# Finer semaphore waits in a gated linear-attention layer, and layer-norm moments taken one layer earlier, in a twelve-layer kernel

### Which function is being tuned?

```python
x = x + 0.5 * _L0_ffn_ref(_layernorm(x), ...)   # x: (4, 256, 512) f32
x = x + _L0_attn_ref(_layernorm(x), ...)        # softmax layer, 32 heads of 16, 8 kv heads, causal, rope
x = x + 0.5 * _L0_ffn_ref(_layernorm(x), ...)
x = x + 0.5 * _L1_ffn_ref(_layernorm(x), ...)
x = x + _L1_attn_ref(_layernorm(x), ...)        # gated layer, 32 heads of 128, 8 kv heads
x = x + 0.5 * _L1_ffn_ref(_layernorm(x), ...)
x = x + 0.5 * _L2_ffn_ref(_layernorm(x), ...)
x = x + _L2_attn_ref(_layernorm(x), ...)        # softmax layer, 32 kv heads
x = x + 0.5 * _L2_ffn_ref(_layernorm(x), ...)
x = x + 0.5 * _L3_ffn_ref(_layernorm(x), ...)
x = x + _L3_attn_ref(_layernorm(x), ...)        # softmax layer, causal, rope, 32 kv heads
x = x + 0.5 * _L3_ffn_ref(_layernorm(x), ...)
...
# the gated layer, per 128-row chunk of a sequence
scores = jnp.einsum('bhnid,bhnjd->bhnij', qc, kc)
y_intra = jnp.einsum('bhnij,bhnjd->bhnid', scores * decay, xc)
...
rms = jnp.sqrt(jnp.mean(jnp.square(y), axis=-1, keepdims=True) + RMS_EPS)
y = y / rms * gnorm_w
gate = (hidden_states @ Wg.T).reshape(B, L, H, D)
y = y * (gate * jax.nn.sigmoid(gate))
```

### Which lines change?

In the gated layer the gates of heads 0 and 1 wait for the first Ln eviction only and those of heads 2 and 3 for the second, and `rk` is counted twice: after the rotated keys, and after the copies of the values, which only the third score matmul waits for. The moments of items 1 and 2 of a softmax layer are taken in the layer before, ahead of its last residual addition; those of item 3 move from slot -2 to -5, and the roots from slots -1 to 2 to slots -4 to -1. In the layers with fewer kv heads (`full` false) the first output band moves from slot 13 to 12, and the first weight slot from 20 to 22.

```diff
-                  ..., ("rk", 1), ...
+                  ..., ("rk", 2), ...
...
-WEIGHT_SLOTS = {20: 0, 32: 1, 49: 2, 66: 3}
+WEIGHT_SLOTS = {22: 0, 32: 1, 49: 2, 66: 3}
...
-        12: [("m", b, 2)] + [("r", b - 1, 0)] * c["full"],
-        13: [("r", b - 1, k) for k in range(2) if k == int(c["full"]) or (k and b == BATCH)],
+        12: [("m", b, 2), ("r", b - 1, 0)],
+        13: [("r", b - 1, 1)] * (c["full"] or b == BATCH),
...
+            def gather(l, nb):
+
+                if nb:
+                    E.to(l - 1, nb)
+                    E.need("res", 2)
+                else:
+                    E.to(l, 1)
+                    E.need("res", 0)
+                for t in range(TT):
+                    ins = dve.bn_stats(stats[:, t, :], x[:, 2 * nb + t, :])
+                E.link(ins)
+                for t in range(TT):
+                    ins = dve.bn_aggr(amv[:, max(nb - 1, 0), t, :], stats[:, t, :])
+                E.link(ins)
... (VectorE, l0f)
+                if LAYERS[l + 1] in SOFTMAX:
+                    gather(l + 1, 1)
+                    gather(l + 1, 2)
                 E.to(l, BATCH - 1)
                 add_res(BATCH - 1, (4, 5), scl[:, 3:4])
... (VectorE, ffn)
+                    if b == BATCH - 1 and l < len(LAYERS) - 1 and LAYERS[l + 1] in SOFTMAX:
+                        gather(l + 1, 1)
+                        gather(l + 1, 2)
+                        E.to(l, b)
                     add_res(b, (2 * pair_of(l, b), 2 * pair_of(l, b) + 1), 0.5)
... (VectorE, softmax; its own gather(nb) is taken out)
-                gathers = {-4: 1, -3: 2, -2: 3, 45: 0}
+                gathers = {-5: 3, 45: 0}
...
-                        gather(gathers[slot])
-                    if -1 <= slot < 3 or 46 <= slot < 50:
-                        roots(3 if slot < 3 else 1, (slot + 1) % 47 % 4)
+                        gather(l, gathers[slot])
+                    if -4 <= slot < 0 or 46 <= slot < 50:
+                        roots(3 if slot < 0 else 1, (slot + 4) % 50)
... (VectorE, gated layer)
-                        ins = rope(lk, PS[:, 2:3, 0:SEQ], 1)
+                        E.sig(rope(lk, PS[:, 2:3, 0:SEQ], 1), "rk", 1 if g % 2 == 0 else 2)
                         if g % 2 == 0:
-                            E.link(ins)
                             both = PS[:, 5, :].rearrange("p (t a d) -> p a t d", t=TT, a=2)
                             dve.tensor_copy(lv.rearrange("p (t d) -> p t d", t=TT), both[:, 0])
-                            ins = dve.tensor_copy(lvs[:, b, :].rearrange("p (t d) -> p t d", t=TT), both[:, 1])
-                        E.sig(ins, "rk")
+                            E.sig(dve.tensor_copy(lvs[:, b, :].rearrange("p (t d) -> p t d", t=TT), both[:, 1]), "rk")
... (TensorE, gated layer)
-                        E.need("lnb", 0)
-                        E.sig(wide(3, wg1, b), "pg")
+                        E.need("lnb", -1)
+                        wide(3, wg1, b, range(2))
+                        E.to(l, g * BATCH + b)
+                        E.need("lnb", 0)
+                        E.sig(wide(3, wg1, b, range(2, GH)), "pg")
...
                         for j, (bank, kt, qt) in enumerate(((0, 0, 0), (1, 1, 1), (5, 0, 1))):
+                            if j == 2:
+                                E.need("rk", 2)
```

More of the change, by code:

```diff
@@ L88, in _incs @@
     t["td"] = {s: (0, 2 * SOFTMAX[s]["turns"], 0) for s in soft}
-    for n, k in (("pq", 1), ("pk", 1), ("pg", 1), ("rq", 1), ("rk", 1), ("dex", 2), ("dsel", 1), ("ps", 3), ("mm", 3),
+    for n, k in (("pq", 1), ("pk", 1), ("pg", 1), ("rq", 1), ("rk", 2), ("dex", 2), ("dsel", 1), ("ps", 3), ("mm", 3),
                  ("py", 2), ("ge", 2), ("gl", 1), ("ge1", 1), ("gt", 2), ("sq", 2), ("sqh", 2), ("ql", 2), ("pss", 2), ("lnb", 2), ("rs", 2), ("zz", 2), ("ff", 2),
@@ L1416, in maxima @@
                         E.sig(dve.tensor_tensor(nm[:, o_ % 2, 1, :], nm[:, o_ % 2, 1, :], nm[:, o_ % 2, 2, :], ALU.min), "nm")
[L1418 to L1424, removed]
-                    E.link(ins)
-                    for t in range(TT):
-                        ins = dve.bn_aggr(amv[:, max(nb - 1, 0), t, :], stats[:, t, :])
-                    E.link(ins)
                 def roots(n, part):
```

### Where does the old version spend its time?

How to read it: one execution, slowest core, us unless ns; L and a number is a source line. 1 busy time by engine, 2 the same in 40 slices (tenths; PEclk the granted TensorE clock), 3 DMA queues, 4 the chain that set the end, 5 groups by cost and what they waited for, 6 DMA issues and landing times.

```text
span 2045.9 us, 37716 instructions
## 1 busy us (share of the span) xinstructions
PE 1888.4 (92%) x14840; PEld 1525.4 (75%) x14840; DVE 1334.2 (65%) x2554; ACT 1070.9 (52%) x1912; POOL 805.4 (39%) x1080
## 2 busy tenths in 40 slices
PE   5789987899999999999999999988999979899997
PEld 5667765887888878788888888766777757677775
DVE  6676782655677777778777776655656635766753
ACT  3434552644666656666666566632555534244543
POOL 6799992741243433443343425474000335000001
PEclk8978998988999999999999999999999989899999
DMA  3100000201121211211121111011000111000001
GB/s 113 32 2 2 3 3 8 73 11 34 42 63 52 62 43 52 63 52 63 47 66 54 52 58 57 21 60 54 2 2 2 42 33 42 1 3 2 3 3 42
DMA packets 45679, 72.49 MB, mean 35 GB/s; under 512 B 4768, under 2 KB 14112, under 8 KB 45504
## 3 DMA queue, kind: packets, MB, share of 16 engines
q1 hardware_dynamic: 35248, 52.05, 8.1%
q10 hardware_dynamic: 9776, 17.44, 3.0%
q0 software_dynamic: 480, 0.60, 0.1%
HBM read 67.44 MB, written 2.23 MB: 34 GB/s over the span
## 4 chain that ended last, share of the span: by engine, by line
PE 74%; DVE 8%; ACT 7%; issue 5%; POOL 3%; DMA 1%; ACTq 1%; POOLq 0%; DVEq 0%; SPq 0%
PE PS L1747 44%; PE PS L2133 4%; PE PS L2009 4%; PE PS L1897 4%; PE PS L1971 3%; PE PS L1953 3%; ACT fa L1186 2%; PE PS L1991 2%; DVE small L1411 1%; PE PS L2144 1%; PE PS L2147 1%; PE PS L2145 1%; PE PS L1763 1%; PE PS L1919 1%; ACT fa L1168 1%
## 5 line engine op out<-in xcount | busy, mean ns | idle before, releaser
L1747 PE MATMUL PS<-wC,xT 128*128 128x256 f32 (+2 forms) x1776 | 301.9, 325 | 10.1 <-DVE xT L1521 5.0
L1055 ACT ACTIVATE fa<-PS 128x384 f32<-128x384 f32 (+1 forms) x384 | 181.5, 526 | 229.4 <-PE PS L1974 227.8
L1747 PEld LDWEIGHTS PS<-wC,xT 128*128 128x128 f32 x1776 | 257.5, 198 | 35.2 <-issue 12.1
L1411 DVE TENSOR_REDUCE small<-PS 128x3 f32<-128x384 f32 (+1 forms) x384 | 213.3, 598 | 68.3 <-PE PS L1953 66.2
L1747 PE MATMUL PS<-wC 128*128 128x512 f32 x768 | 192.5, 406 | 0.0
L674 POOL CAST wC<-stage 128x512 fp32r<-128x512 f32 x94 | 62.0, 659 | 292.4 <-PE PS L1747 230.7
L1747 PEld LDWEIGHTS PS<-wC 128*128 128x128 f32 x768 | 144.2, 188 | 43.8 <-issue 13.6
L886 POOL TENSOR_TENSOR wC<-fa,wC 128x512 fp32r<-128x512 f32 x64 | 89.5, 1418 | 190.7 <-ACT wC L1177 190.7
L1747 PE MATMUL PS<-xT,wC 128*128 128x256 f32 x1152 | 148.6, 288 | 4.1 <-ACT fa L1168 4.1
L1747 PE MATMUL PS<-rt,wC 128*128 128x256 f32 x1152 | 147.2, 286 | 4.9 <-ACT fa L1168 4.9
L799 POOL TENSOR_SCALAR small<-small 128x2 f32<-128x2 f32 x34 | 7.6, 224 | 364.5 <-DVE small L1305 320.7
(11 more groups left out here) (279 smaller groups left out, 3999.8 us busy)
## 6 DMA issues: line engine op xcount, KB each, us to landing
fa<-scratch_G ACTq DMA_DIRECT2D x66, 256.0 KB, 4.2
stage<-in_w_l1a_q SPq DMA_DIRECT2D x32, 256.0 KB, 3.3
stage<-in_w_l1a_g SPq DMA_DIRECT2D x32, 256.0 KB, 2.9
stage<-in_w_l1a_o SPq DMA_DIRECT2D x32, 256.0 KB, 3.3
stage<-in_w_l1a_kv SPq DMA_DIRECT2D x17, 256.0 KB, 3.3
stage<-in_w_l2a SPq DMA_DIRECT2D x12, 256.0 KB, 2.7
stage<-in_w_l3a SPq DMA_DIRECT2D x12, 256.0 KB, 2.7
x<-in_x SPq DMA_DIRECT2D x4, 512.0 KB, 9.9
```

What stands on the lines that cost most here:

```text
L1055: E.sig(act.activation(V.pt[:, 2 * (i % 2) + j, 0:cols], PS[:, j, 0:cols], ACT.Exp, scale=c["scale"]), "pt")
L1411: E.sig(dve.tensor_reduce(nm[:, o_ % 2, 0:n, h:h + 1].rearrange("p t h -> p (t h)"), PS[:, 2 + j, 0:384 if c["causal"] else 512].rearrange ...
L1747: ins = pe.matmul(dst, a, b_, start=(i == 0 and not begun), stop=(i == len(terms) - 1), skip_group_check=True)
```

### What were the times without the change?

| | us |
|---|---|
| time, median of 3 runs | 2043.77 (2039.29 to 2043.8) |
| the profiled execution: its own time | 2047.71 |
| the profiled execution: span of the trace | 2045.9 |
| TensorE matmul busy | 1888.4 (92%) |
| VectorE busy | 1334.2 (65%) |
| ScalarE busy | 1070.9 (52%) |
| GpSimd busy | 805.4 (39%) |
| granted TensorE clock, mean | 0.952 of full speed |

### Did it help?

New time over old: 0.994, so faster.

The kernel after took 2031.42 us (median of 5 runs, 2029.91 to 2031.76) against 2043.8 us (2039.29 to 2046.26): ratio 0.994, 95% interval 0.9925 to 0.9954, or 12.3 us less (9.4 to 15.3). The prediction was 10.3 us less, and the time lies in its range. The two profiled executions differ by more than the medians, 2045.9 against 2029.9 us of span, which experiment 1 explains.

A forecast was written before the change was run, and what follows sets the result against it. TensorE was taken to bound the gated layer. Gates 8, scores 3 and softmax starts 1 us sum to 12, less 2 for reappearing waits: about 10 us off 2043.8, so 2033.5 us, range 2025 to 2042.

The forecast's parts named there:

- The main cause: Gated layer: TensorE bounds it and loses time only to waits for other engines; gates 8 us, scores 3 us.
- Gates: Gated layer: heads 0 and 1 wait only for the first Ln eviction; 8 of 9.0 us of waits go.
- Scores: Gated layer: first two score matmuls stop waiting for two copies of the values, about 0.8 us; about 3 us off.
- Waits that reappear: Waits removed come back at other places: 2 us taken off the sum of 12 us.
- The start of the softmax layers: Softmax layers' start: first wait stays, plus some 0.4 us; a root step of about 1 us goes; 1 us counted for three layers.
- The step that a root operation of 1 us leaves the path of a maximum: Softmax layer's start: the root step standing before a maximum, 117.52 to 118.53, is removed, about 1 us.
- the moments taken early lie under the last output products: Layer before a softmax layer: the moments taken earlier are covered by the last output products.
- the strongest way to a slower end: Moved moments, about 3.2 us, delay three last residual additions; gated waits move to scores: 2053 us; chance of slower 0.06.
- Moments, band and weight slot together: Softmax layers' start: 1 us for three layers together from moments and roots; nothing for the band moved one slot.

The follow-up runs named there:

- experiment 1: The gated layer's finer waits alone (gates in two halves, `rk` counted twice) against the kernel before: 2038.32 us against 2045.29, ratio 0.9958.

### Why was the prediction right?

**The main cause** is the gated layer, as forecast. TensorE fills nearly all of it (805 us of 819), and what was left were waits for more than the next instruction needed. With the finer waits of that layer alone the kernel took 2038.32 us where the kernel before took 2045.29 in shared runs (8.6 us less by the ratio of the runs, 0.9958, out of the 12.3 us of the whole change). Runs with an equal granted clock (0.955 to 0.958) show it as well: 2036.7 against 2043.9 us. Taken out of the whole change, the same waits are worth 5.3 us, with some 4.4 us of uncertainty. The stretch from first to last score, in one profiled execution of each of seven kernels, parts them by this piece of the change: 819.4, 818.5, 817.4 and 816.4 us without it, 813.1 with the split gates alone, 811.5 and 809.6 with both finer waits, all at a granted clock of 1.00.

**Gates: the mechanism was right, the size nearly.** The step said that the first of two Ln evictions lands 0.63 us ahead of the second, more than the mean wait of 0.56 us, so that 8 of 9.0 us go. The wait fell to 2.2 us in the kernel after, and the split gates alone gave 6.5 us (3.7 to 9.2). The 16 steps of the odd head groups, where all 16 waits were, went from 404.9 to 399.0 us together. The margin is thin: in the step shown the products start 0.1 us after the first eviction ends. In two steps ScalarE was 1.0 and 1.5 us longer in issuing transfers ahead of the evictions, and there TensorE still waits, 0.85 and 1.38 us. A table load of 1.28 us stands ahead of these evictions in the trace. The Trainium skill, ScalarE: Activation LUTs, section What ACT_TABLE_LOAD costs, gives about 1283 ns for it, which agrees. The split follows the banks: the trace shows the gates being written from 654.73 us on, while the second eviction, from the other bank, reads until 655.25. The Trainium skill, PSUM — Partial Sum Buffer, section PSUM bank collisions raise a hardware error, asks for semaphore guards by bank, which this split keeps; no run here tried to go without.

**Scores: right in the waits, not to be told in the time.** The step said that two copies of about 0.8 us leave the path of the first two score matmuls, 3 us in all. The waits of the scores went from 6.6 us in four places to 3.1 in three; each fell by about 0.8 us (the longest from 3.1 to 2.3), and what is left is the rotation of the keys, which stays in front. With both finer waits the kernel was 2.1 us below the one with the split gates alone (8.6 less 6.5, two measured differences, each with some 2.7 us of uncertainty), and its gated stretch was 1.6 us shorter, where kernels with the same gated layer lie up to 3.0 us apart.

**Waits that reappear: 2 us was about right in the gated layer, but the largest came elsewhere.** Three smaller waits at the gated layer grew from 4.5 us to 5.9 in the profile (for GpSimd's low parts 2.7 to 3.0, for the products of VectorE 1.8 to 2.4, and 0.5 new for a weight split). At the last softmax layer another 2.4 us appeared, told below.

**The start of the softmax layers: the steps held only in part.** The step said that item 3's moments, now ahead of both subtractions, leave TensorE's first wait as it was, plus 0.4 us. In the first softmax layer it went from 4.07 to 5.29 us. The three kernels with the moved moments have 5.29 or 5.30 us there, the four without 4.07 (twice), 4.32 and 5.15, since a subtraction in that wait took 0.68 to 1.76 us; so not all of the 1.2 us need be the change's. In the last softmax layer the same wait fell, from 5.93 to 5.48 us, and over all three layers it went from 12.0 to 12.8. The step that a root operation of 1 us leaves the path of a maximum held in VectorE's order. What it is worth is not shown: from the first maximum to the fourth the layer took 10.9 us (107.69 to 118.61) where it took 13.2 (105.37 to 118.53), but three other kernels with the old order took 11.5 to 12.1, and the granted clock was 0.66 against 0.60.

**That the moments taken early lie under the last output products held in the first softmax layer and failed in the last.** In the first they ran from 86.44 to 89.60 us, the 16 products from 84.52 to 90.00. In the last they ran from 1728.88 to 1732.05 us, the products ended at 1730.19, and TensorE waited 3.43 us for the residual addition behind the moments, where it had waited 0.99. So the strongest way to a slower end, 3.2 us in each of three layers, came true in one of them, with 2.4 us; the second kept its 0.98 us. It was too small to decide, and the gated layer's wait did not move on to the scores.

**Moments, band and weight slot together were put at 1 us, and what they are worth stays open.** Alone, the moments gave 2.0 us (from 0.6 slower to 4.7 faster) and band and slot 0.8 us (from 2.0 slower to 3.5 faster); together, without the gated part, 7.0 us (3.7 to 10.2). By subtraction from the whole change they are worth 3.7 us. The 7.0 us go with the granted clock, whose mean was 0.958 in these runs and 0.9535 in those of the kernel before beside them. Runs at an equal clock, 0.955 to 0.958, took 2041.9 and 2042.6 us. Whether the moved work raises the clock, and by what, no run shows. The whole change has more than its parts at equal clock: its four runs at 0.957 and 0.958 took 2031.5 us, the kernel before at these clocks 2043.7 (5 runs of another session). Some 4 us of the 12.3 thus have no cause that is shown, and that the forecast of 10 came so near is in part luck.

### What carries over to other kernels?

Where a wait covers two buffers that are freed one after the other, wait for the first and start the part of the work that needs only that; the wait goes whole if it was shorter than the distance between the two releases, and if enough work (here 24 products of 0.125 us each, 48 in 6.01 us) covers the second. Attribute a gain by a stretch whose length scatters little: here the layer at full clock (816.4 to 819.4 us in four kernels that leave it as it was) told the main part in single profiles, while the layers at a varying clock moved by more than the whole gain of a part with nothing changed in them. Where times go with the clock, compare runs at an equal clock too. When work is taken off the head of a stage, look at what is put there instead, and at what it now stands in front of; here one item's moments replaced another's in front of the same wait, and the moved ones held back a residual addition by 2.4 us.

### What did the runs show of the hardware that was not expected?

The run-to-run scatter of one kernel is as large as the change, and goes with the granted clock. Over 35 runs of the kernel before the time was 2039.3 to 2053.46 us; the 7 runs with a mean granted clock of 0.952 or less took 2049.5 us on average, the 9 with 0.956 or more 2042.8. The softmax layers are where it shows. The last of them, with the same instructions in the kernel before and in the one with only the gated layer changed, in windows (columns as above):

```profile
1736.40:2016.20 279.80, 260.67 (x3117) 202.77 (x3114) 179.12 (x380) 121.11 (x256) 4.35 (x15) 0.95 0.01 2
```

```profile
1722.70:2008.20 285.50, 266.39 (x3117) 206.58 (x3115) 179.18 (x380) 121.37 (x256) 4.38 (x15) 0.93 0.01 2
```

The matmuls number 3117 in both, VectorE's busy time is the same to 0.1 us, and the layer is 5.7 us longer at the lower clock. In these layers TensorE runs in short pieces between short waits, and part of the time at the lower of its two levels, 1.2 GHz, and not 2.4; the gated stretch was granted 1.00 in every profile.

ScalarE loads tables four times a step in the gated layer, 1.28 us each: ahead of the Ln and of the Exp of the norm (652.69 and 655.27 in the step shown), and ahead of the Ln and of the Exp of the gates, 32 loads of each kind. The Trainium skill, ScalarE: Activation LUTs, section Table sets: the hidden batching unit, names a set that holds both functions, which would need one load for a Ln and the Exp behind it. This trace shows two each time. No run here tried a single set.
